# Feed-forward step 1 of a transformer layer: who issues w1's reload, and in which chunks norms and sums stand

### What is the reference?

```python
ln_out = layernorm(hidden_states, ln1_s, ln1_b)
q, k, v = jnp.split(ln_out @ w_qkv + b_qkv, 3, axis=-1)
x = hidden_states + merge_heads(attention(split_heads(q), split_heads(k), split_heads(v), ltor_mask)) @ w_ao + b_ao
ln_out = layernorm(x, ln2_s, ln2_b)
q = ln_out @ w_q + b_q
k, v = jnp.split(encoder_states @ w_kv + b_kv, 2, axis=-1)
x = x + merge_heads(attention(split_heads(q), split_heads(k), split_heads(v), cross_mask)) @ w_co + b_co
ln_out = layernorm(x, ln3_s, ln3_b)
return x + gelu(ln_out @ w1 + b1) @ w2 + b2
```

### What does the change do?

In step 1 the reload of w1 (`load_w1`) moves from SyncE's list to ScalarE's: the first unit behind chunk 1, the next ones just before the high halves of the unit ahead. The norms of step 2 stand in chunks 1 to 4 instead of 4 to 7, the turns in 4 to 7 instead of 7 to 10, the sums and halves of w1 in chunks 4 to 13 instead of 1 to 15, the rows' sums in 8 instead of 11 and their halves in 10 and 12 instead of 13 and 14. SyncE loads the residuals last instead of first, and GpSimd adds the bias to them in chunk 13 instead of 8 to 11. In the first attention group VectorE adds the bias row (`add_row`) at the end of slot 0 instead of at the start of slot 2, does the second norm in slot 1, inverts the sums of slot 1 within slot 2, and does the work on group 2's rows a slot later. In the last group the first output projection is done whole in slot 7, the second norm of the last rows moves from GpSimd to VectorE, and the bias is added to the residuals a slot or two later. What is computed is the same.

```diff
 # TensorE, attention
                     def slot(g, n, cur, prev, nxt):
-                        if n in (0, 3) and prev:
+                        if (n == 3 or n == 0 and not leads(g)) and prev:
                             outputs(g - 1, n // 3, 0, cur)
+                        if n == 7 and not nxt and not leads(g):
+                            outputs(g, 0, 0, False)
...
 # VectorE, attention
-                        if n == 2 and opens(g):
-                            add_row(int(crosses(g)))
-                        if n != 1 and (cur if n >= 2 else prev):
+                        if n == 2 and opens(g) and crosses(g):
+                            add_row(CROSS)
+                        if (g, n) != (0, 3) and n != 1 and (cur if n >= 2 else prev):
                             invert_sums(*lag(g, n, 2))
...
                         if cur or prev or n < 4:
                             split_weights(g, n)
+                        if (g, n) == (0, 2):
+                            invert_sums(0, 1)
                         for what, k, b in flips(g, n, nxt, True):
                             (flip_x if what == "x" else flip_enc)(k, b)
...
                         if (g, n) == (0, 0):
                             statistics(1, 0)
-                            for k in (0, 1, 4, 5, 6, 7):
+                            for k in (0, 1, 4, 5):
                                 norm_part(1, k)
-                        elif (g, n) == (0, 2):
+                            add_row(SELF)
+                        elif (g, n) == (0, 1):
+                            norm_part(1, 6)
+                            norm_part(1, 7)
+                        elif (g, n) == (0, 3):
                             statistics(2, 0)
                             norm_part(2, 0)
-                        elif (g, n) == (0, 3):
+                        elif (g, n) == (0, 4):
                             norm_part(2, 1)
-                        elif ahead and g != -1 and (g, n) != (0, 1):
+                            norm_part(2, 4)
+                        elif ahead and g != -1 and (g, n) != (0, 2):
                             norm_part(g + 2, n)
...
-                        if n in (5, 7) and not known(g, 2):
+                        if n in (5, 7) and (not known(g, 2) or isinstance(g, int) and g == gN + 1):
                             norm(g, (n - 5) // 2)
...
 # GpSimd, attention
-                        if n == (2 if g != 0 else 4) and g != -1 and norms_ahead(g):
+                        if n == (2 if g != 0 else 5) and g != -1 and norms_ahead(g):
                             root(g + 2, 0)
                             root(g + 2, 1)
-                        if n in (5, 7) and norms_ahead(g) and known(g, 0) and g != -1:
+                        if n in (5, 7) and norms_ahead(g) and known(g, 0) and g != -1 and nxt:
                             norm(g + 2, (n - 5) // 2)
-                        if n == 6 and cur:
+                        if n == 6 and cur and nxt:
                             residual(g, 0)
                         if n == 0 and prev:
+                            residual(g - 1, 0 if leads(g) else 1)
+                        if n == 2 and leads(g):
                             residual(g - 1, 1)
...
 # feed-forward part
-            S_HERE = {3: (0, 1), 4: (2,), 5: (3,), 7: (4,), 8: (5, 6), 9: (7,), 11: (8, 9), 12: (10, 11),
-                      14: (12, 13), 15: (14, 15)}
-            S_MADE_HERE = {1: 0, 6: 1, 10: 2, 13: 3}
-            XO_HERE = {13: range(0, 4), 14: range(4, 7)}
-            FLIP_HERE = {7: 0, 8: 1, 9: 2, 10: 3}
+            NORM_AT = 1
+            S_HERE = {5: (0, 1), 6: (2, 3), 8: (4, 5), 9: (6, 7), 11: (8, 9, 10, 11), 13: (12, 13, 14, 15)}
+            S_MADE_HERE = {4: 0, 6: 1, 9: 2, 11: 3}
+            XO_HERE = {10: range(0, 4), 12: range(4, 7)}
+            FLIP_HERE = {4: 0, 5: 1, 6: 2, 7: 3}
...
 # SyncE, step 1
                     def first():
-                        for b in range(MB):
-                            load_res(0, b)
-                        load_w1(0)
                         for b in (0, 1):
                             load_x(1, b)
                         for j in range(2):
                             pass_pieces(j)
-                        load_w1(1)
-                        for j in range(2, 6):
+                        load_x(1, 2)
+                        pass_pieces(2)
+                        load_x(1, 3)
+                        for j in range(3, FC):
                             pass_pieces(j)
-                        for b in (2, 3):
-                            load_x(1, b)
-                        for j in range(6, 8):
-                            pass_pieces(j)
-                        load_w1(2)
-                        for j in range(8, FC):
-                            pass_pieces(j)
-                        load_w1(3)
+                        for b in range(MB):
+                            load_res(0, b)
...
 # ScalarE, step 1
+                    def load_w1(u):
+
+                        if u > 0:
+                            act.wait_ge(m["s_made"], 4 * u)
+                        act.dma_start(w_raw[:], units[UP][u].rearrange("(c p) f -> p c f", p=P)
+                                      ).then_inc(m["m_raw_in"], 16)
...
+                            if k == 1:
+                                load_w1(0)
                             for n in S_HERE.get(k, ()):
+                                if n % 4 == 0 and n < 12:
+                                    load_w1(n // 4 + 1)
                                 s_high(n)
...
 # VectorE, step 1
                         for k in range(FC):
-                            b = k - 4
+                            b = k - NORM_AT
                             if 0 <= b < MB:
                                 statistics(1, b)
...
 # GpSimd, step 1
                         for k in range(FC):
-                            if 8 <= k < 8 + MB:
-                                residual(0, k - 8)
-                            if 0 <= k - 4 < MB:
-                                root(1, k - 4)
+                            if 0 <= k - NORM_AT < MB:
+                                root(1, k - NORM_AT)
                             if k in S_MADE_HERE:
                                 make_s(S_MADE_HERE[k])
-                            if k == 11:
+                            if k == 8:
                                 make_t(1)
+                            if k == 13:
+                                for b in range(MB):
+                                    residual(0, b)
```

More of the change, by code:

```diff
@@ L1434, in store @@
                         sp.dma_start(dst[row(g, b)], res_t[:, b]).then_inc(m_stored[b], 16)
[L1436 to L1441, removed]
                     def pass_pieces(j):
```

### Where does the old version spend its time?

One profiled execution on the slowest core, in us unless ns is written; L12 is line 12 of the kernel. 1 busy time (PEld: TensorE's weight loads), 2 busy tenths in 40 slices (PEclk: granted clock), 3 DMA queues, 4 the chain that ended last, 5 costly groups with the idle time before them and its releaser, 6 DMA issues. The chain is left out here.

```text
span 1712.1 us, 43085 instructions
## 1 busy us (share of the span) xinstructions
PE 1646.7 (96%) x14350; PEld 1135.2 (66%) x14350; DVE 1212.0 (71%) x3902; ACT 1089.8 (64%) x3259; POOL 711.3 (42%) x856
## 2 busy tenths in 40 slices
PE   3799999999999999999999997899999999999999
PEld 2567777677776776777767763446666666666665
DVE  6778878787776678888878774786656565666553
ACT  2578778778887888888878874563434344343433
POOL 0365656556565565565655654340202112020210
PEclk9899999999999999999999999999999999999999
DMA  5242223233232233332333313412111010101010
GB/s 163 74 128 90 83 91 95 92 87 100 84 98 69 79 103 104 101 115 97 108 114 103 97 60 115 138 49 75 44 32 56 21 56 19 64 13 63 1 50 25
DMA packets 85392, 135.10 MB, mean 79 GB/s; under 512 B 14208, under 2 KB 22400, under 8 KB 85248
## 3 DMA queue, kind: packets, MB, share of 16 engines
q1 hardware_dynamic: 85248, 133.23, 24.4%
HBM read 108.02 MB, written 25.17 MB: 78 GB/s over the span
## 5 line engine op out<-in xcount | busy, mean ns | idle before, releaser
L1271 POOL TENSOR_TENSOR a_p_s<-a_p_s,a_rcp 128x512 f32<-128x512 f32 x256 | 266.6, 1041 | 402.7 <-DVE a_rcp L899 402.4
L768 ACT ACTIVATE a_p_s<-a_t_s,a_mx 128x128 f32<-128x128 f32 x1024 | 398.8, 397 | 9.1 <-DVE a_mx L890 9.1
L1568 PE MATMUL m_ps_y<-w,m_g_r 128*128 128x512 f16 x1536 | 344.9, 379 | 2.1 <-DVE m_g_r L1703 2.1
L890 DVE CUSTOM_DVE_ANT_0 a_t_s<-a_ps_s,a_m_add 128x128 f32<-128x128 f32 x1024 | 237.0, 287 | 49.8 <-DVE a_ps_s L880 49.4
L1568 PEld LDWEIGHTS m_ps_y<-w,m_g_r 128*128 128x128 f16 x1536 | 150.0, 98 | 169.4 <-DVE m_g_r L1703 3.5
L1626 ACT ACTIVATE m_g_t<-parts,bias_cols,back 128x512 f32<-128x512 f32 x112 | 90.5, 808 | 240.3 <-DVE parts L1727 240.3
L768 ACT ACTIVATION_READ_ACCUMULATOR a_p_s<-a_t_s,a_mx 128x1 f32 x1024 | 198.1, 193 | 0.0
L759 ACT COPY a_pT<-a_ps_t 128x512 f32<-128x512 f32 x256 | 149.0, 582 | 68.5 <-PE a_ps_t L561 68.2
L1703 DVE SCALAR_TENSOR_TENSOR m_g_r<-m_g_t,up_by,m_g_r 128x512 f16<-128x512 f32 x128 | 109.4, 855 | 117.5 <-ACT m_g_r L1637 117.5
L582 PE MATMUL a_ps_q<-a_xT,w 128*128 128x256 f16 x1536 | 190.2, 274 | 0.0
L880 DVE TENSOR_TENSOR a_ps_s<-a_ps_s,a_m_mul 128x512 f32<-128x512 f32 x256 | 173.9, 679 | 19.2 <-PE a_ps_s L552 19.2
(11 more groups left out here) (151 smaller groups left out, 2953.2 us busy)
## 6 DMA issues: line engine op xcount, KB each, us to landing
w_stage<-in_w SPq DMA_DIRECT2D x64, 256.0 KB, 3.4
a_x_t<-in_x SPq DMA_DIRECT2D x32, 256.0 KB, 2.7
a_res_t<-in_x SPq DMA_DIRECT2D x32, 256.0 KB, 3.2
x_after_self<-a_y_t SPq DMA_DIRECT2D x32, 256.0 KB, 2.1
w_stage<-in_ctx SPq DMA_DIRECT2D x32, 256.0 KB, 3.2
a_x_t<-x_after_self SPq DMA_DIRECT2D x32, 256.0 KB, 2.6
a_enc_t<-in_ctx SPq DMA_DIRECT2D x32, 256.0 KB, 3.6
a_res_t<-x_after_self SPq DMA_DIRECT2D x32, 256.0 KB, 3.0
```

The source lines that it names most:

```text
L768: last = nc.scalar.activation(p_s[:, n % 2, j], t_s[:, n % 2, j], ACT.Exp, scale=-1.0, bias=mx[:, n % 2, j:j + 1], accum_out=sums[:, n % 2 ...
L890: last = nc.vector.tensor_tensor_reduce(out=t_s[:, n % 2, j], in0=ps_s[:, j, c], in1=m_add[:, b], scale=-1.0, scalar=LEAST, op0=ALU.add, o ...
L1271: nc.gpsimd.tensor_tensor(p_s[:, n % 2], p_s[:, n % 2], rcp[:, n % 2].unsqueeze(2).to_broadcast([P, HQ, P]), ALU.mult).then_inc(s["normal" ...
L1568: last = nc.tensor.matmul(ps_y[b][:], g_r[:, k % 4, hg, b * P:(b + 1) * P], w2[hw][:, j // KC, j % KC], start=(k == 0 and x == 0), stop=(k ...
```

### How fast was the old version?

| what | us |
|---|---|
| device time, median of 3 | 1714.22 (1712.44 to 1714.35) |
| device time of the profiled execution | 1713.72 |
| span of the profiled execution | 1712.1 |
| TensorE matmul busy | 1646.7 (96%) |
| VectorE busy | 1212.0 (71%) |
| ScalarE busy | 1089.8 (64%) |
| GpSimd busy | 711.3 (42%) |

### What happened to the run time?

The edit saved 0.67% of the run time.

| what | before | after |
|---|---|---|
| device time, median | 1713.33 us | 1701.51 us (1700.28 to 1702.81) |
| ratio | 1 | 0.9933, 95% interval 0.9921 to 0.9946 |
| span of the profiled execution | 1712.1 us | 1700.9 us |

What follows compares the result with a forecast made beforehand. The prediction took TensorE to bound most of the span, so only its idle time could be won: 5 us in the first group, 3 at the hand-over, 7 in step 1, 1714.2 - 15 = 1699 us, between 1689 and 1709.

Steps and rivals of the forecast that it cites:

- the first attention group: First attention group: earlier bias row and reciprocal win 5 us of two TensorE waits, 7.7 us together.
- the hand-over: Last attention group to feed-forward part: 3 us of TensorE's 5.1 us waiting, by freeing GpSimd and filling one gap.
- step 1: Feed-forward step 1: four TensorE waits, 9.5 us together, shrink; 7 us counted, since ScalarE must wait for sums.
- only TensorE's idle time can be won back: Whole kernel: the change gains only where TensorE stands idle, in three places, 15 us in sum.
- The chain of waits: Whole kernel: over most of the span this chain was said to be TensorE itself.
- the softmax chain: First attention group: the next blocks' softmax can take some back, so 5 of 7.7 us are counted.
- The step on ScalarE's waits: Feed-forward step 1: ScalarE must wait for sums before three reloads, so 7 of 9.5 us are counted.
- The strongest way to be slower: Step 1: three ScalarE waits cost TensorE 2.9 us each, neither end gains; about 1723 us, chance of slower 0.04.

### Why was the prediction right, and where a step of it was not?

The kernel went from 1713.3 to 1701.5 us; forecast were 1699 us and a range of 1689 to 1709, from three terms: 5 us in the first attention group, 3 at the hand-over, 7 in step 1. That only TensorE's idle time can be won back, and in these three places, held: TensorE's busy time is 1645.3 us after and was 1646.7 before, so 9.8 of the span's 11.2 us are idle time. What carries this is TensorE's busy share of 96%. The chain of waits, from which the prediction reasoned, does not show it for most of the span: in the kernel before it begins at 1052 us and is TensorE's own for 33% of the span.

**Main cause.** TensorE waits less, and most of the gain is made in step 1 of the feed-forward part: waits of 2.9 us for GELU, 2.7 for operand halves, 2.1 for rounding remainders and 1.8 for copies of turned rows are gone, and one new stall of 6.1 us stands against them. With the step 1 part of the change alone the kernel took 1705.03 us against 1713.13 (ratio 0.996, interval 0.9946 to 0.9973), with the attention part alone 1708.36 us (0.9975, 0.9965 to 0.9984). Step 1 needs two things together, weight pieces that come first, and operand halves of step 2 that stand ahead of the last of w1's halves in VectorE's list. With the residual loads ahead of the weight pieces again, the changed kernel took 1706.75 us, 5.2 more: the first piece landed at 1056.0 us instead of 1052.7, the first unit of w1's reload then went out at 1062.6 us instead of 1057.7, and a weight piece asked for 1.5 us behind it took 6.4 us, with GELU and TensorE waiting behind it. With norms, turns and sums in their old chunks and the new order of loads it took 1707.6 us, 6.1 more: step 2 began with a wait of 6.4 us for its operands, of which an estimated 4 us come from GpSimd's bias additions. The new order of loads puts these last, and beside them VectorE's operations took 1.7 us instead of 0.7. Either one undone takes back most of step 1's gain, so the gains of the two cannot be told apart by adding.

**The term that was mis-sized: the first group.** The prediction counted 5 us of two waits of 3.90 and 3.79 us; 2.0 came. The bias row was moved ahead as described, and its wait fell to 0.28 us. But the second norm took the place in VectorE's list that the bias row had left, so that the reciprocal of the first block of scores stayed at 60.07 us (60.06 before). TensorE arrived sooner at a block that was not ready sooner, and waited 2.86 us for it. The second block's reciprocal did come sooner, as the prediction had it (63.65 us instead of 68.06), and its wait was 1.43 us. All TensorE's waits of over 0.2 us from 56 to 76 us add up to 5.5 us, from 7.7. The prediction named this risk, the softmax chain, and gave it 2.7 us; of the 7.7 us, 5.7 were not won.

**The hand-over.** Counted 3 us, measured 2.1. The waits for GpSimd's probabilities fell from 5.1 to 2.0 us, as GpSimd no longer had a norm to do in between. Part of that was turned into other waits, of which those for turned rows and for halves of the context make 4.8 us after and made 3.0 before.

**Step 1.** Counted 7 us, measured 6.8; that the size fits so well is luck, as it was not made up in the way described. The four waits above, 9.5 us together, were to shrink, less 2.5 us for ScalarE's waits for GpSimd's sums before three reloads. The first half held: the four waits are gone. So are 1.9 us that the sum did not have, which the kernel before lost at the start of step 2 (its first two products took 3.45 and 3.35 us instead of 2.13 and 2.78, at a granted clock of 0.61 from 1144 to 1148 us). The step on ScalarE's waits failed. ScalarE found the sums made at two of these reloads, and waited 2.9 us before the last one while TensorE went on. What the reload by ScalarE costs came by another way: at 1082.1 us it sent 1 MB just ahead of a weight piece, the piece took 8.2 us to land, ScalarE stood before it, and TensorE lost 3.6 us of waiting and 2.5 us at half clock. With a quarter of that one reload, the rest of its data left out, the piece took 3.4 us, the stall was gone, and the kernel took 1698.0 us; of the 6.1 us only 3.5 came back, as TensorE then waited longer for the last halves of w1's sums (2.41 us instead of 0.78) and 0.7 us for rounding remainders. With all reloads issued by SyncE, behind the pieces of the same chunks, it took 1696.85 us, 4.7 us less than with ScalarE. So within the changed kernel the issue by ScalarE is a loss that the rest of the change covers; with the old lists the change of issuer was not run alone.

The Trainium skill, page "DMA: Bandwidth & Descriptors", section "Queues, rings and completion order", says that SyncE and ScalarE each have a queue of their own on the same 16 DMA engines, and that an engine takes turns, packet by packet, between the queues that have work for it. By turns alone a piece of 256 KB on SyncE's queue would overtake a reload of 1 MB on ScalarE's. The trace does not show that: the reload of 1082.09 us landed after 9.3 us, at 1091.4, and the piece asked for 1.5 us behind it at 1091.8. From 1086 to 1087.4 us ScalarE's queue moved 0.49 MB and SyncE's 0.03 MB. Whether the engines had packets of the piece to take in that time is not shown.

The strongest way to be slower that the prediction gave, 1723 us with three holds of ScalarE for sums and no gain at the ends, is not what happened: the one hold that cost TensorE time was for a weight piece, and the ends gave 4.1 us.

Open stays what makes the reload by SyncE better: it goes out 2.2 us earlier (1079.9 us, at once when the sums are made), so that both pieces of the next chunk come behind it instead of one ahead and one behind, and it shares the pieces' queue. No run here separates these.

### What carries over to other kernels?

When a wait is taken away, look up what the engine comes to next and whether that is ready any sooner; the gain ends at the first operand that is not. A large background load costs by what it is put in front of: ask of each issue which small transfer follows it, which engine stands in order before that transfer, and what else is behind it in that engine's list. Where two parts of a change remove two waits on the same stretch, test each with the other left in: here each one undone took back most of the gain of both. And look at what a load that is moved last takes with it: the work that uses it comes late too, beside whatever stands there.

### What did the runs show of the hardware?

After the wait of 3.58 us at 1091 us TensorE's granted clock was 0.50, the lower of its two levels (1.2 GHz), from 1095 to 1100 us, and one `up` took 5.30 us instead of 2.75. After a wait of 2.05 us in the kernel before the `up` at 1064.7 us took 2.76 us, at a clock of 1.00. So the longer wait cost 2.5 us on top of itself. The length of the wait alone does not decide it: with the residuals loaded first, a wait of 2.38 us was followed by a clock of 0.62 from 1098.5 to 1103 us and an `up` of 4.45 us; with a quarter of the second reload, one of 2.41 us was followed by a clock of 1.00 from 1132 to 1136 us.

In the first 4 us after the second reload was issued the DMA engines moved little with two queues, though they were busy in the second half. The windows (PEclk, DMA share and GB/s last) of the changed kernel, then with the reload by SyncE:

```profile
1082.00:1084.00 2.00, 2.00 (x11) 0.91 (x10) 1.20 (x3) 1.92 (x4) 0.00 (x0) 1.00 0.29 47
1084.00:1086.00 2.00, 2.00 (x13) 1.13 (x11) 0.95 (x3) 1.90 (x4) 0.00 (x0) 1.00 0.91 165
```

```profile
1080.00:1082.00 2.00, 2.00 (x13) 1.07 (x12) 1.18 (x2) 0.87 (x2) 0.00 (x0) 1.00 0.60 134
1082.00:1084.00 2.00, 2.00 (x11) 0.91 (x10) 1.62 (x3) 2.00 (x5) 0.00 (x0) 1.00 0.98 356
```

At 0.91 and 0.98 of their time the engines moved 165 and 356 GB/s. This is seen in one stretch of one execution of each; its cause is not shown.

VectorE's low halves of two weight pieces took 1.42 us alone and 3.43 us beside GpSimd's sums, in the timeline of VectorE after:

```profile
1065.29 1.42 DVE L1795 SCALAR_TENSOR_TENSOR w<-w_stage,up_by,w 128x512 f16<-128x512 f32 x2 [2.13 <-ACT w L1675]
...
1076.06 3.43 DVE L1795 SCALAR_TENSOR_TENSOR w<-w_stage,up_by,w 128x512 f16<-128x512 f32 x2
```

The Trainium skill, page "SBUF — State Buffer", section "SBUF: two separate sides", says that a VectorE operation with two inputs in SBUF and a GpSimd operation that reads SBUF lock each other out, one whole instruction at a time. The trace agrees: beside sums of 1.60 to 1.72 us each, each of these operations takes about 1.7 us, instead of 0.7.
